# Cross attention on one Trainium2 core: bursts of three key tiles between scores and sums, where there were two

## The chip, the cores and the metric

The kernel runs on one core of a Trainium2 chip, in a single launch. The metric is the device time of the launch in microseconds (us), as the median of several runs. The engines are named as in the profile: PE is TensorE (the matmuls), PEld its weight loads, DVE is VectorE, ACT is ScalarE, POOL is GpSimd, SP issues most transfers.

## The reference

The kernel computes one block of a perceiver: cross attention of 512 tokens to 8192 context rows, then self attention, then a mixture of experts, each with a residual. Only the cross attention is touched here. Cut to what matters:

```python
q = _ln((x @ Wq + bq).reshape(b, s1, H, HD), qn_w, qn_b)      # 512 tokens, 16 heads of 64
k = _ln(kv[..., :HD], kn_w, kn_b)                             # 8192 context rows
v = kv[..., HD:]
s = jnp.einsum('bhqd,bhkd->bhqk', q, k) * SCALE
p = jax.nn.softmax(s, axis=-1)
ctx = jnp.einsum('bhqk,bhkd->bhqd', p, v)
return (ctx + ctx_dca) @ Wo + bo                              # ctx_dca: 16 more keys, done in an earlier stage
```

## The kernel before

The program is a row of stages, each in a block of its own that all engines enter and leave together: preparation, projection of the context, `cross_attention`, its output projection, self attention, experts.

`cross_attention` works on pairs of heads (8 pairs) and, within a pair, on 16 chunks of 512 keys. A chunk is a step `g` (0 to 127, `ALL` = 128 of them), and a step has four key tiles `i` of 128 keys (`KT` = 4), so there are 512 tiles, counted `t = 4g + i`. For each tile:

- PE, `scores(g, i)` (L1107): six matmuls of 64 rows by 512 columns, three for each head of the pair. The two heads use different halves of the array's rows, and their keys and queries are split in high and low parts (fp32r). They write one PSUM bank for each head, bank number `t % 3` (`BANKS` = 3). The first matmul waits until ACT is done with the tile three before (`e_ready`).
- ACT, `exps(g, i)` (L1022): one exponential for each of the two heads, from the bank to the buffer `e`, which holds two steps.
- PE, `sums(g, i)` (L1121): for each head a plain fp32 matmul with 128 rows and 64 columns of weights (the values) and 512 columns of exponentials, which adds to the bank `acc`. Each shows as two records in the trace. It waits for both exponentials of its tile.
- DVE, `add_exps` (L1042): adds the exponentials of two tiles to the running denominator.

Once in a pair, after the scores of the first tile of step 5, `totals` (L1130) sums the denominators of the pair before over the partitions. SP loads the keys and values of a step four steps ahead (`DEEP` = 4): `load_step` waits for the scores and for the sums of the step whose buffers it fills.

The order on PE is that of the loop at the end: it issues the scores of two tiles, then the sums of the two tiles before them. PE takes its matmuls in this order; a wait of one holds all behind it.

Of the kernel before, what the change touches and what calls it, by code (L numbers as in the profile page):

```python
# [28 lines left out]
KT = CHUNK // P  # L29
# [561 lines left out]
ALL = PAIRS * STEPS  # L591
# [339 lines left out]
def cross_attention(nc, io, keep):  # L931


    with ExitStack() as ctx:
        def sb(name, shape, dt=F32):
            return ctx.enter_context(nc.sbuf_tensor("a_" + name, shape, dt))

        def psum(name, shape, dt=F32):
            return ctx.enter_context(nc.psum_tensor("a_" + name, shape, dt))
# [3 lines left out]

        DEEP = 4
        BANKS = 3
        q = sb("q", [P, 2, 2, TOK], F32R)
        k_in = sb("k_in", [P, DEEP, 2, CHUNK], F32R)
        v_in = sb("v_in", [P, DEEP, KT, P])
# [8 lines left out]

        score = [[psum(f"score{j}{i}", [P, TOK]) for i in range(BANKS)] for j in range(2)]
        acc = [psum(f"acc{i}", [P, TOK]) for i in range(2)]
# [9 lines left out]
        with nc.Block() as block:  # L969
# [42 lines left out]
            def _(act):  # L1012
                def exps(g, i):
# [5 lines left out]
                    for j in range(2):  # L1019
                        column = (i * 4 + p % 4) * 4 + 2 * (p // 4) + j  # L1020
                        act.wait_ge(scored, 2 * t + j + 1)
                        nc.scalar.activation(e[:, b, j, i, :], score[j][t % BANKS][:], ACT.Exp, bias=keep["guard"][:, 2 * p + j, masked:masked + 1],  # L1022
                                             scale=keep["rstd"][:, chunk, column:column + 1]).then_inc(e_ready, 1)
# [69 lines left out]
            @block.tensor  # L1093
            def _(pe):
                def scores(g, i):
                    p, chunk = divmod(g, STEPS)
                    b, t = g % DEEP, KT * g + i
                    if t >= BANKS:
                        pe.wait_ge(e_ready, 2 * (t - BANKS) + 2)
                    if i == 0:  # L1100
                        pe.wait_ge(in_k[b], 16 * (g // DEEP + 1))
                        if chunk == 0:
                            pe.wait_ge(in_q[p % 2], 16 * (p // 2 + 1))
                    for a, (kh, part) in enumerate([(0, 0), (0, 1), (1, 0)]):
                        for j in range(2):
                            rows = slice(j * XD, (j + 1) * XD)
                            last = nc.tensor.matmul(score[j][t % BANKS][:], k_in[rows, b, kh, i * P:(i + 1) * P], q[rows, p % 2, part, :], start=(a == 0), stop=(a == 2))  # L1107
                            if a == 2:
                                last.then_inc(scored, 1)

                def sums(g, i):
                    p, chunk = divmod(g, STEPS)
                    b, t = g % DEEP, KT * g + i
                    pe.wait_ge(e_ready, 2 * t + 2)
                    if i == 0:
                        pe.wait_ge(in_v[b], 16 * (g // DEEP + 1))
                        if chunk == 0 and p >= 2:
                            pe.wait_ge(inverted, p - 1)
                    for j in range(2):
                        rows = slice(j * XD, (j + 1) * XD)  # L1120
                        last = nc.tensor.matmul(acc[p % 2][rows, :], v_in[:, b, i, rows], e[:, g % 2, j, i, :],  # L1121
                                                start=(chunk == 0 and i == 0), stop=(chunk == STEPS - 1 and i == KT - 1))
                    if i == KT - 1:
                        last.then_inc(summed, 1)

                def totals(p):
                    pe.wait_ge(den_ready, p + 1)
                    pe.wait_ge(acc_taken, p + 1)
                    for j in range(2):
                        last = nc.tensor.matmul(acc[p % 2][j * XD:(j + 1) * XD, :], ones[:], den[:, j, :], start=True, stop=True)  # L1130
                    last.then_inc(den_banked, 1)

                pe.wait_ge(consts, 1)
                for n in range(2 * ALL + 1):
                    if n < 2 * ALL:
                        g, i = n // 2, 2 * (n % 2)
                        scores(g, i)
                        scores(g, i + 1)
                        if i == 0 and g >= STEPS and g % STEPS == 5:
                            totals(g // STEPS - 1)  # L1140
                    if n >= 1:
                        g, i = (n - 1) // 2, 2 * ((n - 1) % 2)
                        sums(g, i)
                        sums(g, i + 1)
                totals(PAIRS - 1)


# [1125 lines left out]
def build(nc, io):  # L2273

    with ExitStack() as ctx:
# [39 lines left out]
        with nc.cleanup_on_exit(), ExitStack() as inner:  # L2315
            keep["rstd"] = inner.enter_context(nc.sbuf_tensor("rstd_all", [P, STEPS, KT * XH], F32))
            with ExitStack() as early:
                for name, shape in (("c_raw", [P, CK, CHUNK]), ("k_blocks", [P, PAIRS, 2 * DCA]), ("v_blocks", [P, GROUPS, GH * XD]),
                                    ("largest", [P, XH]), ("tail_mask", [P, 1])):
                    keep[name] = early.enter_context(nc.sbuf_tensor(name, shape, F32))  # L2320
                in_c = keep["in_c"] = nc.alloc_semaphore("in_c")
                keep["q_stored"] = [nc.alloc_semaphore(f"q_stored{i}") for i in range(2)]
                in_w = keep["in_w"] = [nc.alloc_semaphore(f"in_w{i}") for i in range(PAIRS)]
                w_pairs = w_raw[:, :, :].rearrange("p a n -> p (a n)").rearrange("p (a s k d) -> p a s k d", a=PAIRS, s=2, k=CK)

                def load_chunk(sp):
                    sp.dma_start(keep["c_raw"][:], io["ctx_t"][0, :, :, :]).then_inc(in_c, 16)

                def load_weights(sp):
                    for p in range(PAIRS):  # L2330
                        sp.dma_start(w_pairs[:, p, :, :, :], io["wkv"][p, :, :, :, :]).then_inc(in_w[p], 16)

                keep["load_chunk"], keep["load_weights"] = load_chunk, load_weights
                with nc.cleanup_on_exit():
                    prepare(nc, io, keep)
                project_context(nc, io, keep)
            cross_attention(nc, io, keep)
# [65 lines left out]
```

## Time and profile before

| | us |
|---|---|
| median of 3 runs | 2751.13 |
| lowest and highest | 2750.08, 2753.28 |
| the profiled execution, its own time | 2755.04 |
| span in its trace | 2753.3 |
| cross attention in it, first matmul to last sum (909.8 to 1804.0) | 894.2 |

Times in the rows are microseconds from the start of the span unless a column says ns. A row of the timeline gives start, duration, engine, line, operation, output and inputs, the number of instructions merged into it, and in brackets the idle time of that engine before it and what ended it. PE's ends are modelled and matmuls overlap, so the distance between two starts tells more than a duration.

### The profile page before, as it was taken

To read this page: it belongs to the slowest core of one execution; us is meant where nothing else is said; L and a number is where in the kernel's file an instruction comes from. 1 tells how busy PE (TensorE), PEld (TensorE's weight loads), DVE (VectorE), ACT (ScalarE), POOL (GpSimd) and SP (SyncE) were. 2 spreads that over 40 slices of the span, in tenths; PEclk is the share of its full clock that TensorE was granted. 3 is DMA by queue.
4 is the path that set the end of the run, shared out by engine and by line. 5 is a ranking of instruction groups with operands and counts; after the bars stand their busy time and mean duration, and the time that the engine had idled before them with its cause. 6 is when DMAs were issued, how large, how long until landed. Compare 5 with 4: busy or idle time off the path is not lost. (4 is left out here: it accounts for less than half of the span.)

```text
span 2753.3 us, 35590 instructions
## 1 busy us (share of the span) xinstructions
PE 2532.0 (92%) x13416; PEld 1745.3 (63%) x13416; DVE 1590.3 (58%) x1590; ACT 1465.2 (53%) x2181; POOL 276.6 (10%) x189
## 2 busy tenths in 40 slices
PE   6799999999999799999999999977788789999993
PEld 4678777777777344444444444456665578888882
DVE  6643332323322467677676776755375548888884
ACT  2422222222222687877877888732374227877781
POOL 3011321213131100000000000000000020000002
PEclk9899999999999899999999999989898899999996
DMA  5434545454544545653333333312631167877414
GB/s 223 141 123 136 162 151 162 150 157 153 165 149 138 202 143 198 191 176 123 115 117 120 114 121 115 96 69 86 180 81 44 47 257 285 343 294 272 161 62 176
DMA packets 194746, 426.74 MB, mean 155 GB/s; under 512 B 19264, under 2 KB 95712, under 8 KB 192032
## 3 DMA queue, kind: packets, MB, share of 16 engines
q1 hardware_dynamic: 180464, 374.50, 41.3%
q0 software_dynamic: 14128, 50.12, 4.8%
q8 instruction: 105, 1.72, 0.3%
q14 instruction: 49, 0.40, 0.1%
HBM read 341.20 MB, written 154.14 MB: 180 GB/s over the span
## 5 line engine op out<-in xcount | busy, mean ns | idle before, releaser
L1022 ACT ACTIVATE a_e<-a_score,guard,rstd_all 128x512 f32<-128x512 f32 x1024 | 713.4, 777 | 199.3 <-PE a_score L1107 199.3
L1121 PE MATMUL a_acc<-a_e,a_v_in 128*64 128x512 f32 x2048 | 495.3, 604 | 0.0
L1107 PE MATMUL a_score<-a_q,a_k_in 64*128 64x512 f32 x3072 | 427.0, 410 | 16.2 <-DMA a_k_in<-k_scratch 16.2
L1107 PEld LDWEIGHTS a_score<-a_q,a_k_in 64*128 64x128 f32 x3072 | 270.1, 185 | 270.2 <-ACT a_e L1022 206.1
L721 ACT ACTIVATE sums<-c_kp,bias_k 128x512 fp32r<-128x512 f32 x128 | 88.2, 689 | 533.0 <-PE c_kp L873 533.0
L1042 DVE TENSOR_TENSOR x_now<-x_now,a_e 128x2048 f32<-128x2048 f32 x120 | 274.6, 2290 | 122.3 <-ACT a_e L1022 122.2
L1042 DVE TENSOR_TENSOR a_e_more<-a_e_more,a_e 128x2048 f32<-128x2048 f32 x120 | 274.4, 2289 | 115.1 <-ACT a_e L1022 115.0
L784 DVE SCALAR_TENSOR_TENSOR sums<-c_kp,bias_k,sums 128x512 fp32r<-128x512 f32 x128 | 96.1, 751 | 404.1 <-ACT x_now L724 403.8
L1121 PEld LDWEIGHTS a_acc<-a_e,a_v_in 128*64 128x64 f32 x2048 | 124.8, 136 | 239.6 <-issue 166.0
L697 POOL TENSOR_TENSOR rstd_all<-c_var,c_power 128x64 f32<-128x64 f32 x16 | 168.8, 10549 | 616.5 <-DVE c_var L807 616.5
L873 PE MATMUL c_kp<-c_c_hi,c_wk_hi 128*128 128x512 f32 x512 | 204.2, 399 | 10.9 <-DVE c_c_lo L777 7.9
L885 PE MATMUL c_vp<-c_wv_hi,c_c_hi 128*128 128x512 f32 x512 | 206.3, 403 | 0.0
L873 PE MATMUL c_kp<-c_c_lo,c_wk_hi 128*128 128x512 f32 x512 | 203.4, 397 | 0.0
L873 PE MATMUL c_kp<-c_c_hi,c_wk_lo 128*128 128x512 f32 x512 | 203.4, 397 | 0.0
L885 PE MATMUL c_vp<-c_wv_lo,c_c_hi 128*128 128x512 f32 x512 | 202.4, 395 | 0.0
L885 PE MATMUL c_vp<-c_wv_hi,c_c_lo 128*128 128x512 f32 x512 | 202.2, 395 | 0.0
L795 DVE COPY w_raw_next<-c_vp 128x512 f32<-128x512 f32 x128 | 88.6, 692 | 111.8 <-PE c_vp L885 111.5
L2136 DVE TENSOR_TENSOR f_dn_lo<-w_raw_next,f_dn_hi 128x1024 fp32r<-128x1024 f32 x96 | 111.9, 1220 | 67.7 <-ACT f_dn_hi L2077 67.6
L873 PEld LDWEIGHTS c_kp<-c_c_hi,c_wk_hi 128*128 128x128 f32 x512 | 96.8, 189 | 36.7 <-issue 13.4
L885 PEld LDWEIGHTS c_vp<-c_wv_hi,c_c_hi 128*128 128x128 f32 x512 | 96.0, 188 | 34.8 <-issue 12.6
L2131 DVE TENSOR_TENSOR f_gu_lo<-q_t,f_gu_hi 128x1536 fp32r<-128x1536 f32 x64 | 109.6, 1751 | 6.5 <-ACT f_gu_hi L2068 6.5
L2131 DVE TENSOR_TENSOR f_gu_lo<-w_raw_next,f_gu_hi 128x1536 fp32r<-128x1536 f32 x64 | 109.5, 1748 | 4.6 <-ACT f_gu_hi L2068 4.6
(358 smaller groups left out, 4110.2 us busy)
## 6 DMA issues: line engine op xcount, KB each, us to landing
k_scratch<-sums SPq DMA_DIRECT2D x128, 512.0 KB, 2.6
a_k_in<-k_scratch SPq DMA_DIRECT2D x128, 512.0 KB, 3.6
q_t<-in_gate_up_dram SPq DMA_DIRECT2D x64, 768.0 KB, 5.2
w_raw_next<-in_gate_up_dram SPq DMA_DIRECT2D x64, 768.0 KB
w_raw_next<-in_down_dram SPq DMA_DIRECT2D x96, 512.0 KB
vc_scratch<-w_raw_next SPq DMA_DIRECT2D x64, 512.0 KB, 4.2
a_v_in<-vc_scratch SPq DMA_DIRECT2D x128, 256.0 KB, 2.7
c_raw<-in_ctx_t_dram SPq DMA_DIRECT2D x16, 1024.0 KB
```

Source lines behind the costliest of these rows:

```text
L697: nc.gpsimd.tensor_tensor(keep["rstd"][:, c, :], var[:], power[:], ALU.pow).then_inc(rstd_ready, 1)
L721: nc.scalar.activation(k_out[:, n % KB4, 0, :], kp[n % 2][:], ACT.Identity, bias=keep["bias_k"][:, p:p + 1]).then_inc(k_hi_ready, 1)
L784: nc.vector.scalar_tensor_tensor(out=k_out[:, n % KB4, 1, :], in0=kp[n % 2][:], scalar=keep["bias_k"][:, p:p + 1], in1=k_out[:, n % KB4, 0 ...
L795: nc.vector.tensor_copy(v_out[:, c % 2, i, h * TOK:(h + 1) * TOK], vp[n % 2][:]).then_inc(v_ready, 1)
L873: last = nc.tensor.matmul(kp[n % 2][:], w[:, k, p * P:(p + 1) * P], x[:, b, k, :], start=(k == 0 and a == 0), stop=(k == CK - 1 and a == 2))
L885: last = nc.tensor.matmul(vp[n % 2][:], x[:, b, k, i * P:(i + 1) * P], w[:, k, h * TOK:(h + 1) * TOK], start=(k == 0 and a == 0), stop=(k ...
L1022: nc.scalar.activation(e[:, b, j, i, :], score[j][t % BANKS][:], ACT.Exp, bias=keep["guard"][:, 2 * p + j, masked:masked + 1], scale=keep[ ...
L1042: nc.vector.tensor_tensor(to[:, :, half, :], to[:, :, half, :], e[:, g % 2, :, half, :], ALU.add).then_inc(e_added, 1)
L1107: last = nc.tensor.matmul(score[j][t % BANKS][:], k_in[rows, b, kh, i * P:(i + 1) * P], q[rows, p % 2, part, :], start=(a == 0), stop=(a = ...
L1121: last = nc.tensor.matmul(acc[p % 2][rows, :], v_in[:, b, i, rows], e[:, g % 2, j, i, :], start=(chunk == 0 and i == 0), stop=(chunk == ST ...
L2131: nc.vector.tensor_tensor(gu_lo[:, part, :, :].rearrange("p k s n -> p (k s n)"), gu_raw[q], gu_hi[:, part, :, :].rearrange("p k s n -> p ...
L2136: nc.vector.tensor_tensor(dn_lo[:, j, :], dn_raw[j], dn_hi[:, j, :].bitcast(F32), ALU.subtract).then_inc(lo_dn[j], 1)
```

## The change

The loop on PE goes through the same 512 tiles, cut into bursts of `BURST` = 3 tiles: 170 bursts of three and a last one of two, where there were 256 of two. Each turn issues the scores of a burst, then `totals` if the first tile of step 5 was in it, then the sums of the burst before. Bursts now cross the edges between steps. What one tile issues, its waits, the number of banks and the buffers stay the same, and so do the programs of ACT, DVE, POOL and SP (in their rows only the line numbers move).

```diff
         BANKS = 3
+        BURST = 3
...
                 pe.wait_ge(consts, 1)
-                for n in range(2 * ALL + 1):
-                    if n < 2 * ALL:
-                        g, i = n // 2, 2 * (n % 2)
+                tiles = [divmod(t, KT) for t in range(KT * ALL)]
+                bursts = [tiles[t:t + BURST] for t in range(0, KT * ALL, BURST)]
+                for now, then in zip(bursts + [[]], [[]] + bursts):
+                    for g, i in now:
                         scores(g, i)
-                        scores(g, i + 1)
+                    for g, i in now:
                         if i == 0 and g >= STEPS and g % STEPS == 5:
                             totals(g // STEPS - 1)
-                    if n >= 1:
-                        g, i = (n - 1) // 2, 2 * ((n - 1) % 2)
+                    for g, i in then:
                         sums(g, i)
-                        sums(g, i + 1)
                 totals(PAIRS - 1)
```

On PE, one turn of the loop in the middle of the stage before (`a_e_ready` counts finished exponentials; a row without waits goes with the row above it):

```order
L1107 MATMUL a_score<-a_q,a_k_in 128x512 [waits a_e_ready]
L1107 MATMUL a_score<-a_q,a_k_in 128x512 x5
L1107 MATMUL a_score<-a_q,a_k_in 128x512 [waits a_e_ready]
L1107 MATMUL a_score<-a_q,a_k_in 128x512 x5
L1121 MATMUL a_acc<-a_e,a_v_in 64x512 [waits a_in_v3,a_e_ready]
L1121 MATMUL a_acc<-a_e,a_v_in 64x512
L1121 MATMUL a_acc<-a_e,a_v_in 64x512 [waits a_e_ready]
L1121 MATMUL a_acc<-a_e,a_v_in 64x512
```

The same place on PE in the changed kernel, where the lines are one further (`a_in_v1` tells that the values of a step have landed):

```order
L1108 MATMUL a_score<-a_q,a_k_in 128x512 [waits a_e_ready]
L1108 MATMUL a_score<-a_q,a_k_in 128x512 x5
L1108 MATMUL a_score<-a_q,a_k_in 128x512 [waits a_e_ready]
L1108 MATMUL a_score<-a_q,a_k_in 128x512 x5
L1108 MATMUL a_score<-a_q,a_k_in 128x512 [waits a_e_ready]
L1108 MATMUL a_score<-a_q,a_k_in 128x512 x5
L1122 MATMUL a_acc<-a_e,a_v_in 64x512 [waits a_e_ready]
L1122 MATMUL a_acc<-a_e,a_v_in 64x512
L1122 MATMUL a_acc<-a_e,a_v_in 64x512 [waits a_e_ready]
L1122 MATMUL a_acc<-a_e,a_v_in 64x512
L1122 MATMUL a_acc<-a_e,a_v_in 64x512 [waits a_in_v1,a_e_ready]
L1122 MATMUL a_acc<-a_e,a_v_in 64x512
```

Six more score matmuls stand ahead of the first sum, so a sum comes three tiles after its scores instead of two, and the first tile of a new step may now stand third in a burst of sums.

The end of the stage on PE before, from the last tile of scores to the totals of the last pair:

```order
L1107 MATMUL a_score<-a_q,a_k_in 128x512 [waits a_e_ready]
L1107 MATMUL a_score<-a_q,a_k_in 128x512 x5
L1121 MATMUL a_acc<-a_e,a_v_in 64x512 [waits a_in_v3,a_e_ready]
L1121 MATMUL a_acc<-a_e,a_v_in 64x512
L1121 MATMUL a_acc<-a_e,a_v_in 64x512 [waits a_e_ready]
L1121 MATMUL a_acc<-a_e,a_v_in 64x512
L1121 MATMUL a_acc<-a_e,a_v_in 64x512 [waits a_e_ready]
L1121 MATMUL a_acc<-a_e,a_v_in 64x512
L1121 MATMUL a_acc<-a_e,a_v_in 64x512 [waits a_e_ready]
L1121 MATMUL a_acc<-a_e,a_v_in 64x512
L1130 MATMUL a_acc<-a_den,a_ones 64x512 [waits a_acc_taken,a_den_ready]
```

The same end in the changed kernel, from the last tile of scores:

```order
L1108 MATMUL a_score<-a_q,a_k_in 128x512 [waits a_e_ready]
L1108 MATMUL a_score<-a_q,a_k_in 128x512 x5
L1122 MATMUL a_acc<-a_e,a_v_in 64x512 [waits a_e_ready]
L1122 MATMUL a_acc<-a_e,a_v_in 64x512
L1122 MATMUL a_acc<-a_e,a_v_in 64x512 [waits a_in_v3,a_e_ready]
L1122 MATMUL a_acc<-a_e,a_v_in 64x512
L1122 MATMUL a_acc<-a_e,a_v_in 64x512 [waits a_e_ready]
L1122 MATMUL a_acc<-a_e,a_v_in 64x512
L1122 MATMUL a_acc<-a_e,a_v_in 64x512 [waits a_e_ready]
L1122 MATMUL a_acc<-a_e,a_v_in 64x512
L1122 MATMUL a_acc<-a_e,a_v_in 64x512 [waits a_e_ready]
L1122 MATMUL a_acc<-a_e,a_v_in 64x512
L1131 MATMUL a_acc<-a_den,a_ones 64x512 [waits a_acc_taken,a_den_ready]
```

Five tiles of sums now stand behind the last scores, where four stood.

## Rows read from the trace of the kernel before

**Rows 1.** The page: the span; busy time, share and instructions of PE, DVE, ACT.

```profile
span 2753.3 us, 35590 instructions
...
PE 2532.0 (92%) x13416; PEld 1745.3 (63%) x13416; DVE 1590.3 (58%) x1590; ACT 1465.2 (53%) x2181; POOL 276.6 (10%) x189
```

**Rows 2.** Stretch of cross attention: length, busy us of each engine, granted clock, DMA share, GB/s.

```profile
909.80:1804.00 894.20, 893.16 (x5148) 396.31 (x5148) 626.78 (x299) 713.40 (x1024) 0.00 (x0) 1.00 0.43 140
```

**Rows 3.** Timeline of one turn in the middle of the stage.

```profile
1306.54 1.23 PEld L1107 LDWEIGHTS a_score<-a_q,a_k_in 64*128 64x128 f32 x12 [0.81 <-ACT a_e L1022]
1306.55 1.65 PE L1107 MATMUL a_score<-a_q,a_k_in 64*128 64x512 f32 x12
...
1307.60 2.79 ACT L1022 ACTIVATE a_e<-a_score,guard,rstd_all 128x512 f32<-128x512 f32 x4 [0.67 <-PE a_score L1107]
...
1308.13 1.94 PE L1121 MATMUL a_acc<-a_e,a_v_in 128*64 128x512 f32 x8
1308.61 0.14 PEld L1121 LDWEIGHTS a_acc<-a_e,a_v_in 128*64 128x64 f32 x2 [0.28 <-ACT a_e L1022]
...
1310.00 1.67 PE L1107 MATMUL a_score<-a_q,a_k_in 64*128 64x512 f32 x12
```

**Rows 4.** Timeline of narrow stretches of the same turn: starts inside the bursts.

```profile
1306.88 1.09 PE L1107 MATMUL a_score<-a_q,a_k_in 64*128 64x512 f32 x8
...
1307.81 0.39 PE L1107 MATMUL a_score<-a_q,a_k_in 64*128 64x512 f32 x2
...
1309.47 0.60 PE L1121 MATMUL a_acc<-a_e,a_v_in 128*64 128x512 f32 x2
```

**Rows 5.** Waits of the stage: who waited for whom, us in total, times, longest.

```profile
PEld a_score L1107 <- ACT a_e L1022: 206.1, 254, 0.8
```

**Rows 6.** Timeline of the start of the stage.

```profile
909.85 4.86 PE L1107 MATMUL a_score<-a_q,a_k_in 64*128 64x512 f32 x24 [16.16 <-DMA a_k_in<-k_scratch]
911.51 5.47 ACT L1022 ACTIVATE a_e<-a_score,guard,rstd_all 128x512 f32<-128x512 f32 x8 [22.64 <-PE a_score L1107]
...
914.64 1.94 PE L1121 MATMUL a_acc<-a_e,a_v_in 128*64 128x512 f32 x8
...
916.51 1.65 PE L1107 MATMUL a_score<-a_q,a_k_in 64*128 64x512 f32 x12
...
919.95 1.65 PE L1107 MATMUL a_score<-a_q,a_k_in 64*128 64x512 f32 x12
```

**Rows 7.** Timeline of a turn with totals (L1130).

```profile
1054.88 1.67 PE L1107 MATMUL a_score<-a_q,a_k_in 64*128 64x512 f32 x12
...
1059.21 1.66 PE L1107 MATMUL a_score<-a_q,a_k_in 64*128 64x512 f32 x12
```

**Rows 8.** Timeline of the end of the stage.

```profile
1797.76 1.67 PE L1107 MATMUL a_score<-a_q,a_k_in 64*128 64x512 f32 x12
...
1799.36 3.65 PE L1121 MATMUL a_acc<-a_e,a_v_in 128*64 128x512 f32 x16
1799.84 0.14 PEld L1121 LDWEIGHTS a_acc<-a_e,a_v_in 128*64 128x64 f32 x2 [0.29 <-ACT a_e L1022]
...
1801.13 0.14 PEld L1121 LDWEIGHTS a_acc<-a_e,a_v_in 128*64 128x64 f32 x2 [0.28 <-issue]
1801.65 2.29 DVE L1042 TENSOR_TENSOR a_e_more<-a_e_more,a_e 128x2048 f32<-128x2048 f32 x1 [1.17 <-ACT a_e L1022]
...
1803.86 0.68 DVE L1046 COPY a_o_f<-a_acc 128x512 f32<-128x512 f32 x1
```

**Rows 9.** DMA issues of the stage: KB each, median us to landing.

```profile
a_k_in<-k_scratch SPq DMA_DIRECT2D x124, 512.0 KB, 3.6
a_v_in<-vc_scratch SPq DMA_DIRECT2D x124, 256.0 KB, 2.7
```

**Rows 10.** Group of the adds of the denominator and of the reciprocal.

```profile
L1042 DVE TENSOR_TENSOR x_now<-x_now,a_e 128x2048 f32<-128x2048 f32 x120 | 274.6, 2290 | 122.3 <-ACT a_e L1022 122.2
...
L1062 DVE RECIPROCAL a_inverse<-a_acc 128x512 f32<-128x512 f32 x7 | 23.5, 3350 | 0.0
```

## The prediction

> **What bounds the kernel now.** Read the page first: PE is busy for 92% of a span of 2753.3 us [rows 1]. Then the busy times of the stretch that the change touches: in 894.2 us of cross attention PE is busy all but 1 us, ACT 713.4, DVE 626.8, the granted clock is 1.00 (its full level, 2.4 GHz), and the transfers take 0.43 of their engines [rows 2]. So PE sets the pace, and the question is what PE does with its time. A busy PE is not PE at its peak: the timeline of one turn shows that, if one measures from start to start. A turn issues two tiles of scores at 1306.55, two tiles of sums at 1308.13, and the next scores at 1310.00 [rows 3].
>
> The narrow stretches give the steps inside. The two heads' matmuls start as a pair. The second pair of the scores starts at 1306.88 and the sixth at 1307.81 [rows 4]: four steps of 0.2325 us, one of them over the edge between the two tiles, which carries a wait on ACT and costs no more than the others. The first step is longer: 1306.88 - 1306.55 = 0.33. In the sums the second start is at 1308.61 and the fourth at 1309.47 [rows 3, 4]: two steps of 0.43, again over a tile's edge. The steps at the changes are longer: 0.32 from the last pair of scores to the first sum, 0.48 inside that first sum, 0.53 from the last start of the sums to the next scores.
>
> So one tile without a change of kind takes 3 x 0.2325 + 2 x 0.43 = 1.5575 us. The mean length of a turn: the fourth burst of scores starts at 919.95, the last of 256 at 1797.76 [rows 6, 8], 252 turns in 877.81. Seven of them hold totals and take 1059.21 - 1054.88 = 4.33 [rows 7], 0.87 more than the usual 3.46. (877.81 - 7 x 0.87) / 252 = 3.459. Two tiles are 3.115 of it; **0.344 us is paid once in a turn**, for going from scores to sums and back (the excess of the four long steps: 0.10 + 0.09 + 0.05 + 0.10). A tenth of the stage's time goes there.
>
> Is it a wait for ACT? The table of waits says so: the weight loads of scores sat idle 206.1 us in 254 cases until an exponential ended [rows 5], 0.81 each. But ACT's four exponentials of tiles t and t+1 start at 1307.60 and end at 1310.39 [rows 3], and the scores that start at 1310.00 need only the bank of tile t-1 for their first tile, which was done before 1307.60. The last exponential is still running while PE has begun. So the name in the bracket is the last wait that was passed, and the cost comes with the change of kind.
>
> The Trainium skill (TensorEngine Tiling (Array Packing), Key Properties) has a rule for it: changing the tiling mode drains TensorE, changing the tile alone does not; scores use 64 rows by 128 columns, sums 128 rows by 64 columns. For its price the skill (TensorE: Matmul & The Clock Gate, Single matmul latency) gives a constant of about 166 ns over the streaming at the full clock; as an estimate two changes are 0.33 us a turn (the trace has 0.344), and parts 1 and 2 below would save 28.6 instead of 29.7.
>
> **The change, part by part.**
>
> 1. Fewer changes. A turn of three tiles takes 3 x 1.5575 + 0.344 = 5.0165 us, where 1.5 turns took 5.19. From the scores of tile 6 to those of tile 510 lie 168 turns instead of 252: 168 x 5.0165 = 842.8 against 252 x 3.459 = 871.7, **28.9 less**. The price of a third score tile in a burst is not in the trace at the full clock. It lies between a second tile (0.70) and a first one (0.80, with its long step); 168 x 0.10 would give back 17. I take the second tile's, since the long step comes right behind the sums and the edge between tiles has none. The sums are seen in longer runs: at the end four steps from 1799.84 lie within one run, and from 1799.84 to 1801.13 each is 0.43 [rows 8].
>
> 2. The start. PE issues tiles 0 to 3 from 909.85, ACT works from 911.51 in steps of 0.67, the first sums start at 914.64 and tile 6's scores at 919.95 [rows 6]. Now tiles 4 and 5 come before any sum. Tile 4 can start at 914.64 (tile 1's exponentials end at 911.51 + 3 x 0.67 + 0.78 = 914.3), tile 5 waits for tile 2's until 915.65, and its scores are over at 916.5; three sums (3 x 0.86) and the change on either side (0.15) take it to 919.2. **0.75 less**.
>
> 3. The totals. They stand where they stood, behind the scores that hold the first tile of step 5, up to two tiles earlier or later in the order; 7 x 0.87 stays. They wait for DVE's add of tiles 14 and 15 and for fold_again. At worst they follow the scores of tiles 18, 19, 20. Counted from the start of that burst: tile 15 was the first of the burst before, its exponentials ended at -5.02 + 1.05 + 0.67 + 0.78 = -2.5; the add takes 2.29 [rows 10], to -0.2, and fold_again, on half as many elements, half of that (an estimate), to +1.0. PE reaches the totals after three tiles of scores, 3 x 0.6975 + 0.10 + 0.09 = +2.3. So 1.3 us of room; cost 0, and 2 for all seven as the bound if DVE has a queue there.
>
> 4. The end. The last adds on DVE follow the last exponentials, as before: the add from 1801.65, then the copy at 1803.86 [rows 8], 6.1 after the last scores started. PE now has five sums behind those scores: 1.6 + 0.05 + 5 x 0.86 + 0.17 = 6.1. Both end together; 0 to 0.2 more. I take 0.2. The next stage starts for all engines after this one, so what is won here moves everything behind it.
>
> 5. Buffers. Values are given back up to two tiles later (3.3 us) and SP's next load of keys queues behind that one. Both are asked for about three steps (20 us) ahead and land in 3.6 and 2.7 us [rows 9], so 13 us of cover remain. A buffer of exponentials is needed again eight tiles (13.4 us) later; DVE's add of 2.29 and even the reciprocal's 3.35 before it [rows 10] fit. Cost 0.
>
> Sum: 28.9 + 0.75 - 0.2 = 29.5 less, against the profiled execution's own 2755.04: 2725.5. That execution is 3.9 above the median of 2751.13, so the median goes to **2721.6 us**.
>
> **The rivals.**
>
> The third bank. Three banks and bursts of three leave none spare: the third scores of a burst need the exponentials of the tile just before the burst. By the rows they do not wait: from a burst's start the first exponential comes after 1.05 (1307.60 - 1306.55), six of them last 5 x 0.67 + 0.78, and end at 5.2; the third tile's scores come at 5.02 + 1.5 = 6.5. That is 1.3 us of room. It ends on the **slower** side if PE in fact starts no scores of a burst before the last exponential of the one before, as the 0.81 in the brackets suggests. Then a turn is 5.2 plus the 0.05 of a handover, 171 x 5.25 = 898 against 256 x 3.459 = 885.5: 12 more, 2763. It decides from a wait of 0.17 us per burst (5.19 - 5.02), beyond the room. Against it: in the trace of before the next scores start 0.39 before the last exponential ends. The skill (TensorEngine Tiling (Array Packing), PSUM Bottleneck) warns that with a faster TensorE the emptying of PSUM becomes the bound; the trace says not yet, with 4.0 us of ACT in a turn of 5.0. Chance 0.05.
>
> The long step belongs to a score tile that follows at least one whole tile, or the third tile starts like a first one (the bound in part 1): 17 given back, 2738.7. For it speaks only that no row shows a third tile at this clock; against it the equal steps over the edge. Chance 0.07.
>
> The pace is ACT's handover after all, per tile and not per turn, and the same 1.73 us a tile stays: no change, 2751. For it speaks the table of waits [rows 5], against it the times above. Chance 0.06.
>
> More than forecast: with bursts of three the changes cost less than 0.344 (a longer run hides part of it). 168 x 0.05 would be 8 more, 2713. Chance 0.02.
>
> **How the numbers follow.** My case has 0.80. Its own range is 2717 to 2727: the three runs of before spread over 3 us, the step of 0.344 is known to about 0.01 (2 us), and totals may cost 2. The range given, 2716 to 2732, also takes in a part of the third tile's price, and leaves out under 2 in 10. A measurement of this kernel can tell about 0.2% (5.5 us) from no change. Faster by more: 0.80 + 0.07 + 0.02 = 0.89; same 0.06; slower 0.05.
>
> **What would show it.** In the changed kernel a turn of 5.02 us from scores to scores, steps of 0.2325 and 0.43 inside, the four long steps as before; ACT idle about 1.0 us once in six exponentials instead of 0.67 in four; cross attention about 865 us long, the stages behind it unchanged; weight loads of scores that name ACT in about 170 cases. I am wrong if a third tile's scores start late (a gap between the fourth and fifth steps of a burst), if the long steps grow, or if the totals' matmuls begin with an idle time that names DVE.

## The result, and the profile after

The changed kernel takes 2718.68 us (median of 4 runs, 2716.57 to 2722.76), before 2752.05 (4 runs, 2750.08 to 2753.28): the ratio is 0.9881, with a 95% interval of 0.9864 to 0.9898. That is 33.4 us less, where 29.5 were forecast. The same kernel was timed again beside the experiments: 2720.55 against 2751.04, ratio 0.9892 (0.9876 to 0.9909), 30.5 less.

The page after, answering to [rows 1], and the stretch of cross attention, answering to [rows 2] (the last row is one turn):

```profile
span 2714.8 us, 35590 instructions
...
PE 2495.5 (92%) x13416; PEld 1755.3 (65%) x13416; DVE 1589.3 (59%) x1590; ACT 1453.7 (54%) x2181; POOL 277.2 (10%) x189
```

```profile
907.17:1768.20 861.03, 860.98 (x5148) 410.35 (x5148) 625.97 (x299) 703.25 (x1024) 0.00 (x0) 1.00 0.43 145
1303.93:1308.92 4.99, 4.99 (x32) 2.38 (x30) 3.45 (x2) 4.11 (x7) 0.00 (x0) 1.00 0.37 147
```

PE's busy share of the span is 92% as before, though the stretch is 33 us shorter: the share doesn't show what was won. The distances from start to start do. The timeline of the changed kernel, from one burst of scores to the next (compare [rows 3]):

```profile
1303.93 2.33 PE L1108 MATMUL a_score<-a_q,a_k_in 64*128 64x512 f32 x18
1304.99 4.12 ACT L1023 ACTIVATE a_e<-a_score,guard,rstd_all 128x512 f32<-128x512 f32 x6 [0.89 <-PE a_score L1108]
...
1306.20 2.80 PE L1122 MATMUL a_acc<-a_e,a_v_in 128*64 128x512 f32 x12
...
1308.92 2.35 PE L1108 MATMUL a_score<-a_q,a_k_in 64*128 64x512 f32 x18
```

A turn of three tiles is 4.99 long. ACT is done with its three tiles at 1309.11, 1.3 before the third tile of the next burst needs the bank of the last (1308.92 and the 1.49 that a third tile comes after its burst's first are 1310.41). ACT's idle time of 0.89 comes once in six exponentials, where about 1.0 was forecast. Narrow stretches show the third tile's place in the burst (compare [rows 4]):

```profile
1304.73 0.85 PE L1108 MATMUL a_score<-a_q,a_k_in 64*128 64x512 f32 x5
...
1305.20 0.39 PE L1108 MATMUL a_score<-a_q,a_k_in 64*128 64x512 f32 x2
...
1305.42 0.62 PE L1108 MATMUL a_score<-a_q,a_k_in 64*128 64x512 f32 x4
...
1305.88 0.39 PE L1108 MATMUL a_score<-a_q,a_k_in 64*128 64x512 f32 x2
```

The fourth pair (the first of the second tile) starts at 1304.73, the sixth at 1305.20, the seventh (the first of the third tile) at 1305.42 and the ninth at 1305.88: 0.22 to 0.24 each, no long step. The third tile's three steps take 1305.88 - 1305.20 = 0.68; the mean over the bursts of this trace is 0.69. The start, a turn with totals and the end, answering to [rows 6 to 8]:

```profile
907.17 6.79 PE L1108 MATMUL a_score<-a_q,a_k_in 64*128 64x512 f32 x36 [16.26 <-DMA a_k_in<-k_scratch]
...
916.62 2.34 PE L1108 MATMUL a_score<-a_q,a_k_in 64*128 64x512 f32 x18
...
1046.53 2.35 PE L1108 MATMUL a_score<-a_q,a_k_in 64*128 64x512 f32 x18
1048.81 1.08 PE L1131 MATMUL a_acc<-a_den,a_ones 128*64 128x512 f32 x4
...
1052.39 2.34 PE L1108 MATMUL a_score<-a_q,a_k_in 64*128 64x512 f32 x18
...
1762.06 1.65 PE L1108 MATMUL a_score<-a_q,a_k_in 64*128 64x512 f32 x12
...
1768.20 0.69 DVE L1047 COPY a_o_f<-a_acc 128x512 f32<-128x512 f32 x1
```

And the waits of the stage, answering to [rows 5]:

```profile
PEld a_score L1108 <- ACT a_e L1023: 137.4, 170, 0.8
```

Between the profiled executions the spans differ by 38.5 us, more than the medians. 33 of it lie in the stage. The rest is in code that is the same in both: the first score matmul came at 909.85 before and at 907.17 after (907.20 when the changed kernel ran again, 906.7 to 909.7 with bursts of one and four and with two changes), and what follows the stage took 937.2 and 934.3 (937.6 when the changed kernel ran again).

### The profile page after: what moved, and what is told of

It reads as the page before. It is cut to its first block and busy times, and to the rows that moved or that the text cites. A ratio compares the mean times of both kernels' runs of the same rounds, so it can differ in the third digit from the quotient of the medians.

```text
span 2714.8 us, 35590 instructions
## 1 busy us (share of the span) xinstructions
PE 2495.5 (92%) x13416; PEld 1755.3 (65%) x13416; DVE 1589.3 (59%) x1590; ACT 1453.7 (54%) x2181; POOL 277.2 (10%) x189
## 3 DMA queue, kind: packets, MB, share of 16 engines
q8 instruction: 105, 1.72, 0.3%
## 5 line engine op out<-in xcount | busy, mean ns | idle before, releaser
L1023 ACT ACTIVATE a_e<-a_score,guard,rstd_all 128x512 f32<-128x512 f32 x1024 | 703.2, 782 | 176.6 <-PE a_score L1108 175.4
L1122 PE MATMUL a_acc<-a_e,a_v_in 128*64 128x512 f32 x2048 | 476.6, 600 | 0.0
L1108 PE MATMUL a_score<-a_q,a_k_in 64*128 64x512 f32 x3072 | 401.7, 402 | 16.3 <-DMA a_k_in<-k_scratch 16.3
L1108 PEld LDWEIGHTS a_score<-a_q,a_k_in 64*128 64x128 f32 x3072 | 276.8, 185 | 205.8 <-ACT a_e L1023 137.4
L1122 PEld LDWEIGHTS a_acc<-a_e,a_v_in 128*64 128x64 f32 x2048 | 132.2, 136 | 257.9 <-issue 205.1
```

## The experiments

**Bursts of one tile.**

```diff
-        BURST = 3
+        BURST = 1
```

> The changed kernel with bursts of one tile. Theory A (0.344 us once per turn, for the change of TensorE from scores to sums and back): a turn of 1.54 + 0.344 = 1.88 to 1.90 us, 512 turns instead of 171, so 341 x 0.344 = 117 us more than with bursts of three: about 2836. The sums of tile t-1 come 2.8 us after its scores began and its exponentials end at 2.5, so ACT is just in time. Theory B (the gap is a handover with ACT for every tile, whatever the bursts): the pace stays at 1.67 to 1.73 us a tile, 2719 to 2752.

Measured: 2841.45 us, ratio to the kernel before 1.0327 (1.0309 to 1.0344). The timeline from one turn to the next:

```profile
1882.18 0.53 PEld L1108 LDWEIGHTS a_score<-a_q,a_k_in 64*128 64x128 f32 x6 [0.81 <-ACT a_e L1023]
1882.18 0.96 PE L1108 MATMUL a_score<-a_q,a_k_in 64*128 64x512 f32 x6
...
1884.08 0.96 PE L1108 MATMUL a_score<-a_q,a_k_in 64*128 64x512 f32 x6
```

A turn is 1.90, as theory A had it, and the kernel is 90 us slower than before, 121 slower than the changed kernel beside it (2720.55), where 117 were expected. A pace set per tile would have left it alone. ACT is only just in time here, but PE alone takes the same 1.90 for such a turn (last experiment), so ACT doesn't set it. The bracket of 0.81 that names ACT stands here too, once in a turn, whatever the burst.

**Bursts of four tiles over three banks.**

```diff
-        BURST = 3
+        BURST = 4
```

> The changed kernel with bursts of four tiles over the same three banks. Theory A with the room of the banks as read from the trace: the fourth tile's scores could start 2.16 us after the burst's first, but its bank is given back at 1.05 + 0.67 + 0.78 = 2.50, so PE waits 0.4 us, or 0.5 with a restart; a turn is 4.996 + 1.537 + 0.4 to 0.5 = 6.93 to 7.03, 128 of them 887 to 900, against 854 with bursts of three: 2752 to 2765, no better than bursts of two. Rival (banks do not matter, PE only pays for changes): a turn of 6.53, 18 us less than with three: 2700. Theory B: 2719.

Measured: 2766.86 us, ratio 1.0059 (1.0042 to 1.0076). The timeline of a turn, and a narrow view of its fourth tile (1312.98):

```profile
1310.08 2.35 PE L1108 MATMUL a_score<-a_q,a_k_in 64*128 64x512 f32 x18
...
1311.14 5.46 ACT L1023 ACTIVATE a_e<-a_score,guard,rstd_all 128x512 f32<-128x512 f32 x8 [1.58 <-PE a_score L1108]
1312.64 0.53 PEld L1108 LDWEIGHTS a_score<-a_q,a_k_in 64*128 64x128 f32 x6 [0.64 <-ACT a_e L1023]
1312.64 0.97 PE L1108 MATMUL a_score<-a_q,a_k_in 64*128 64x512 f32 x6 [0.21 <-ACT a_e L1023]
...
1312.98 0.63 PE L1108 MATMUL a_score<-a_q,a_k_in 64*128 64x512 f32 x4
...
1313.54 3.65 PE L1122 MATMUL a_acc<-a_e,a_v_in 128*64 128x512 f32 x16
...
1317.12 2.36 PE L1108 MATMUL a_score<-a_q,a_k_in 64*128 64x512 f32 x18
```

Here is a real wait, and it looks different: PE itself, not only PEld, has a bracket, and the fourth tile's scores start at 1312.64 instead of 2.16 after the burst's first, at 1312.24. ACT is done with the first tile of the burst, whose bank the fourth needs, at 1311.14 + 0.67 + 0.78 = 1312.59. The bracket on PE says 0.21 where the start is 0.4 late: the modelled durations of the matmuls before cover the rest. After the wait the first step is long again, 1312.98 - 1312.64 = 0.34. A turn is 7.04 where four tiles at the unhindered pace would take 6.53 (below); theory A had 6.93 to 7.03 and at most 2765, so the wait cost slightly more than expected. In this order of the loop, three tiles are what three banks allow.

**Two changes in a turn of three.**

```diff
-                    for g, i in now:
+                    for g, i in now[:2]:
+                        scores(g, i)
+                    for g, i in then[:1]:
+                        sums(g, i)
+                    for g, i in now[2:]:
                         scores(g, i)
...
-                    for g, i in then:
+                    for g, i in then[1:]:
                         sums(g, i)
```

> Bursts of three, but each turn goes back and forth twice: two tiles of scores, one of sums, one of scores, two of sums. The number of turns, the banks and how far sums lag stay those of the change. Theory A: 0.344 more in each of 171 turns, 59 us more than the changed kernel: 2777. Rival (what made the change faster is the longer lag between scores and sums, or the fewer turns, not the changes of kind): 2719, as the changed kernel.

Measured: 2781.78 us, ratio 1.0117 (1.0100 to 1.0134), 61 more than the changed kernel beside it, and 59 were expected. The banks, the three-tile lag and the number of turns are those of the change; only the second going back and forth was added. The timeline has both:

```profile
1309.84 1.67 PE L1108 MATMUL a_score<-a_q,a_k_in 64*128 64x512 f32 x12
...
1311.44 1.08 PE L1122 MATMUL a_acc<-a_e,a_v_in 128*64 128x512 f32 x4
...
1312.45 0.97 PE L1108 MATMUL a_score<-a_q,a_k_in 64*128 64x512 f32 x6
...
1313.36 1.94 PE L1122 MATMUL a_acc<-a_e,a_v_in 128*64 128x512 f32 x8
...
1315.22 1.67 PE L1108 MATMUL a_score<-a_q,a_k_in 64*128 64x512 f32 x12
```

5.38 for a turn, 0.38 more than 5.00. By the times it is 61 over 171 turns, 0.36; 0.344 was expected.

**The changed kernel again.** No edit.

> The changed kernel once more, on this chip beside the others: 2719, 33 less than before, and a turn of 5.00 us. The forecast had 5.02 and 29.5 less; if the 3 to 4 us beyond it are the execution's luck, this run gives 2722 and a turn of 5.02; if the third tile of scores is cheaper than the second, 2719 and 5.00.

Measured: 2720.55 us, first and last score bursts and the end of the stage within 0.05 us of the first trace. A turn is 5.00, so the third tile is indeed cheaper than 1.5575.

**Half the exponentials, with bursts of two and of three.** ACT computes only columns 0 to 255 of each bank; the other half of `e` is filled with ones once, so the sums are not the reference's.

```diff
-                        nc.scalar.activation(e[:, b, j, i, :], score[j][t % BANKS][:], ACT.Exp, ...
+                        nc.scalar.activation(e[:, b, j, i, 0:256], score[j][t % BANKS][:, 0:256], ACT.Exp, ...
...
+                act.wait_ge(consts, 2)
...
+                nc.vector.memset(e[:, :, :, :, :], 1.0).then_inc(consts, 1)
...
-                pe.wait_ge(consts, 1)
+                pe.wait_ge(consts, 2)
```

> The kernel before with exponentials over only 256 of the 512 columns of each score bank (the other half of the buffer keeps ones), so ACT needs 1.6 us less or so in each turn of 3.46 and its results come earlier; PE's work is the same. Theory A: PE's turn stays 3.46 us, the stage as long as before save some us for filling the buffer once. Theory B (PE waits for ACT): the turn falls towards 3.12, 80 us less.

> The changed kernel with exponentials over only 256 columns. Theory A: PE's turn stays 5.00 us, since the third bank is given back with room to spare already. Rival (the third bank is just in time and PE waits a little in each turn): the turn gets shorter, by up to 0.1 to 0.3 us.

Measured, one execution each: 2753.35 us with bursts of two (2751.43 for the kernel before beside it), 2725.84 with bursts of three. The filling delayed the first score matmul of the second to 914.15, 7 us. The timeline of the one with bursts of two:

```profile
1307.26 1.23 PEld L1109 LDWEIGHTS a_score<-a_q,a_k_in 64*128 64x128 f32 x12 [0.81 <-ACT a_e L1022]
1307.26 1.65 PE L1109 MATMUL a_score<-a_q,a_k_in 64*128 64x512 f32 x12
1308.32 1.93 ACT L1022 ACTIVATE a_e<-a_score,guard,rstd_all 128x256 f32<-128x256 f32 x4 [1.52 <-PE a_score L1109]
...
1310.71 1.67 PE L1109 MATMUL a_score<-a_q,a_k_in 64*128 64x512 f32 x12
```

And of the one with bursts of three:

```profile
1310.19 1.91 PEld L1110 LDWEIGHTS a_score<-a_q,a_k_in 64*128 64x128 f32 x18 [0.81 <-issue]
```

ACT's four exponentials now end at 1310.25, before the next scores, and the turn is still 3.45, with the same 0.81 put down to ACT. With bursts of three the turn stays 4.99 (1310.19 to 1315.18), and the idle time before the weight loads is still 0.81, but now the row names no engine ("issue": nothing that the profile shows was waited for). So ACT is waited for in neither.

**PE alone.** A stretch of matmuls behind the last totals, on data that lie in place, in banks nobody reads any more; it adds work to the changed kernel and takes none away. `by_rows` issues a tile's six matmuls of 64 rows, `by_columns` its two of 64 columns, `whole` two on the whole array; `same` leaves the data fp32r, `plain` takes them as fp32; the last two numbers are tiles in a burst and turns.

```diff
                 totals(PAIRS - 1)
+                pe.wait_ge(e_ready, 2 * KT * ALL)
...
+                alternate(by_rows, same, by_columns, plain, 2, 10)
+                alternate(by_rows, same, by_columns, plain, 3, 10)
+                alternate(by_rows, plain, by_columns, plain, 2, 10)
+                alternate(whole, same, whole, plain, 2, 10)
+                alternate(by_rows, same, whole, same, 2, 10)
+                alternate(whole, same, by_columns, plain, 2, 10)
```

> The changed kernel with a stretch of matmuls appended on PE after the last totals, that wait for no other engine, ten turns of each kind: (1) scores-like (64 rows, fp32r) and sums-like (64 columns, fp32), two tiles each; (2) the same, three tiles each; (3) as (1) but both fp32; (4) whole-array matmuls, fp32r and fp32 by turns; (5) scores-like and whole-array, both fp32r; (6) whole-array fp32r and sums-like fp32. Theory A: turn (2) less turn (1) is one tile, 1.54 to 1.56, and turn (1) is 3.46, with no ACT in play. If the part of the array that a matmul uses (tiling) sets the price, (3) and (5) pay about 0.34 too and (4) nothing; if the change between fp32r and fp32 sets it, (4) pays and (3) and (5) do not. Theory B: no gap in any of them.

Measured: the timeline gives an early and a late turn of each kind, from which the mean is taken (the rows of kind (4) merge into one, so its mean goes from its first start to the start of (5)).

```profile
1778.45 1.66 PE L1155 MATMUL a_score<-a_q,a_k_in 64*128 64x512 f32 x12
...
1806.10 1.67 PE L1155 MATMUL a_score<-a_q,a_k_in 64*128 64x512 f32 x12
...
1809.57 2.33 PE L1155 MATMUL a_score<-a_q,a_k_in 64*128 64x512 f32 x18
...
1854.53 2.35 PE L1155 MATMUL a_score<-a_q,a_k_in 64*128 64x512 f32 x18
...
1859.54 5.42 PE L1155 MATMUL a_score<-a_q,a_k_in 64*128 64x512 f32 x24
...
1924.50 5.42 PE L1155 MATMUL a_score<-a_q,a_k_in 64*128 64x512 f32 x24
...
1931.72 43.88 PE L1164 MATMUL a_score<-a_q,a_k_in 128*128 128x512 f32 x120
1975.54 1.65 PE L1155 MATMUL a_score<-a_q,a_k_in 64*128 64x512 f32 x12
...
2000.05 1.67 PE L1155 MATMUL a_score<-a_q,a_k_in 64*128 64x512 f32 x12
...
2005.56 1.21 PE L1164 MATMUL a_score<-a_q,a_k_in 128*128 128x512 f32 x4
...
2029.53 1.19 PE L1164 MATMUL a_score<-a_q,a_k_in 128*128 128x512 f32 x4
```

| alternating | turn, us | its steps at 0.2325 and 0.43 | left for the changes |
|---|---|---|---|
| (1) as in the kernel, 2 tiles: (1806.10 - 1778.45) / 8 | 3.456 | 3.115 | 0.34 |
| (2) 3 tiles: (1854.53 - 1809.57) / 9 | 4.996 | 4.67 | 0.32 |
| (3) both fp32, which doubles the passes of the scores: (1924.50 - 1859.54) / 9 | 7.218 | 16 x 0.43 = 6.88 | 0.34 |
| (4) whole array, fp32r and fp32: (1975.54 - 1931.72) / 10 | 4.382 | 4 x 0.2325 + 8 x 0.43 = 4.37 | 0.01 |
| (5) 64 rows and whole, fp32r: (2000.05 - 1975.54) / 9 | 2.723 | 10 x 0.2325 = 2.325 | 0.40 |
| (6) whole fp32r and 64 columns fp32: (2029.53 - 2005.56) / 8 | 2.996 | 0.93 + 1.72 = 2.65 | 0.35 |

With no other engine in play, (1) and (2) are the kernels' turns to the last hundredth. The price comes with the part of the array that the matmuls use, and not with fp32r against fp32: (4) pays 0.01, and its ten turns include the changes from (3) and to (5). The last column is what is left by the two steps as read to a hundredth; it is good to some 0.04 (see the first point below).

The weight loads differ too. Two rows of them in kind (4):

```profile
1936.21 1.12 PEld L1164 LDWEIGHTS a_score<-a_q,a_k_in 128*128 128x128 f32 x5 [0.24 <-issue]
1937.56 0.19 PEld L1164 LDWEIGHTS a_score<-a_q,a_k_in 128*128 128x128 f32 x1 [0.24 <-issue]
```

Here a load comes with every step, with at most 0.24 between two, over the changes between fp32r and fp32 as well. In the kernel before, the first load of the scores starts only with its matmul, at 1306.54 and 1306.55, after 0.81 without a load [rows 3]. So at that change no weights are loaded ahead, and this is where the 0.81 comes from. How much of the price is that load, and how much the end of the matmuls before, no run separates.

**Longer bursts, PE alone.** The same stretch with kind (1) only, 1, 2, 3, 4, 6 and 8 tiles; the edit is shown against the stretch above.

```diff
-                alternate(by_rows, same, by_columns, plain, 2, 10)
+                alternate(by_rows, same, by_columns, plain, 1, 10)   # then 2, 3, 4, 6, 8
```

> As the appended stretch of the earlier run, matmuls of PE alone behind the last totals, scores-like (64 rows, fp32r) and sums-like (64 columns, fp32) by turns, ten turns each with 1, 2, 3, 4, 6 and 8 tiles in a burst. Theory A, one price for a turn whatever its length: 1.90, 3.46, 5.00, then 1.54 for each further tile: 6.53, 9.61, 12.69. If the third tile was cheaper (1.54 after 1.56) only by the place of a tile in the burst, the further ones keep to 1.54; if the price of the changes falls with longer bursts, 6 and 8 come out shorter than that; if each tile costs the forecast's 1.5575, they are 6.55, 9.67, 12.78.

Measured: turns of 1.90, 3.46, 5.00, 6.53, 9.65 and 12.68 us; the last two from these rows of the timeline, eight turns apart.

```profile
1957.79 4.42 PE L1155 MATMUL a_score<-a_q,a_k_in 64*128 64x512 f32 x36
...
2034.96 4.42 PE L1155 MATMUL a_score<-a_q,a_k_in 64*128 64x512 f32 x36
...
2057.33 5.73 PE L1155 MATMUL a_score<-a_q,a_k_in 64*128 64x512 f32 x48
...
2158.77 5.73 PE L1155 MATMUL a_score<-a_q,a_k_in 64*128 64x512 f32 x48
```

Narrow views of one burst of eight, at its seventh and its twenty-third pair:

```profile
2071.50 0.62 PE L1155 MATMUL a_score<-a_q,a_k_in 64*128 64x512 f32 x4
...
2075.13 0.61 PE L1155 MATMUL a_score<-a_q,a_k_in 64*128 64x512 f32 x4
```

A further tile costs 1.56, 1.54, 1.53, 1.56 (mean of two) and 1.52: a price of the turn that does not grow or shrink with its length, and a tile price that moves by 0.02. Neither of the two finer expectations (all at 1.54, or all at 1.5575) fits it. The movement is in the steps between score pairs, which are not all 0.2325: they stand between 0.224 and 0.240 in the first part of a burst, and in the burst of eight sixteen steps from 2071.50 take 3.63, 0.227 each. From 1 to 8 tiles the mean is (12.68 - 1.90) / 7 = 1.54 a tile.

## Why the prediction was right, point by point

**Fewer changes (28.9 forecast).** Right in kind, 3.4 short in size. From tile 6's scores to tile 510's the changed kernel takes 1762.06 - 916.62 = 845.44; less seven totals at 0.86, over 168 turns, is 4.996 a turn where 5.0165 was forecast. 871.7 - 839.4 = 32.3 less. The term that was mis-sized is the third tile: 1.5575 from the steps of one turn, where it costs 1.54. Part 1 put its scores between 0.70 and 0.80, and they take 0.69, below the range; the step of 0.2325 was the mean of four unequal steps. There is a plainer way to see it. Both kernels go through the same 504 tiles in this stretch, so the tile's price cancels and only 84 fewer turns are left: 32.3 / 84 = 0.38 a turn, where the prediction had 0.344 and took it as known to about 0.01. The 0.344 was a remainder, a turn less two tiles, and each hundredth too much in a tile takes two from it. The experiment with two changes measures 0.38 without any price of a tile. Why the steps vary between 0.224 and 0.240 stays open; they do so with PE alone, so no other engine is the cause.

**The price per turn (0.344), and the reading that ACT is not waited for.** Shown: bursts of one give 1.90, the second going back and forth adds 0.38 by its turn and 0.36 by the times (61 over 171), half the exponentials change nothing, and PE alone pays the same. The prediction argued it from the exponential that still ran when the scores had begun, and the experiments bear it out. That the Trainium skill's rule (TensorEngine Tiling (Array Packing), Key Properties), a drain at a change of tiling mode and none at a change of tile, is the mechanism fits the table above, (3), (5) and (6) against (4); a drain as such no row shows. The prediction's estimate of 0.33 a turn from the constant in the Trainium skill (TensorE: Matmul & The Clock Gate, Single matmul latency) is 0.01 below its own 0.344 and 0.05 below the 0.38 of two changes.

**The third bank.** The forecast's 1.3 us of room holds in the trace, and half the exponentials did not shorten the turn. The rival's mechanism exists one tile further: with four tiles PE waits and the kernel is 0.6% slower than before.

**The start (0.75), totals (0), the end (-0.2), buffers (0).** From the first score matmul to tile 6's it was 10.10 and is 9.45: 0.65 less. A turn with totals is 5.86 against 5.00: 0.86, no idle time that names DVE. From the last score burst to DVE's copy 6.10 before and 6.14 now. No wait for a DMA after the first.

**The sum.** Stage terms: 32.3 + 0.65 - 0.04 = 32.9. From the first score matmul to DVE's copy it was 894.01 and is 861.03, 33.0 less; the changed kernel's stage took the same 861.0 when it ran again and in the two runs with a stretch behind it. The medians say 33.4 and 30.5, each good to some 5 us, so the forecast of 29.5 was 3.5 short of what the trace shows, and the range took that in. Two slips of the prediction change nothing: 1799.84 to 1801.13 are three steps, not four, and 17 given back on 2721.6 makes 2738.6.

**A better version.** None came out. PE alone would gain from bursts of four or more (1.63 us a tile against 1.67), which is 0.13 for a turn of four, but with three banks for each head's scores the fourth tile's wait makes that turn 0.51 longer, and the other two banks hold the sums of this pair of heads and of the last. Freeing one of them was not tried.

## What to carry to other kernels

Where two kinds of matmul that use different parts of the array alternate on TensorE, count how often it goes back and forth: here each time cost 0.34 to 0.38 us, which no busy share and no idle time of PE shows, only starts against starts. If a change alters only the number of turns, the saving is that number times the price of a turn; measure the price by adding a change, as a remainder it inherits the errors of all steps. Make the bursts as long as the banks allow, and no longer: find the time at which the first bank comes back, and compare it with the time at which the last tile of the burst wants it. A bracket on the weight loads that names another engine is by itself no sign of a wait: here the same 0.81 stood there with ACT named, with ACT's work halved, and with no engine named. The bracket on the matmuls was a wait, but came out too small (0.21 for 0.4); whether a start is late shows only against the same start in a turn that does not wait.

## What the runs showed of the hardware

A change between fp32r and fp32 on the whole array costs nothing that can be measured (4.38 against 4.37 us of steps), while going from 64 rows to the whole array and back, both fp32r, costs 0.40 a turn. After a real wait inside a burst the first step is long again: with bursts of four the fourth tile started 0.4 us late and the turn was 0.51 longer.
